# GpSimd's root and shift of the second normalisation, ahead of the maxima's parts of the same step

**Trace summary.** How to read it: one execution, slowest core, us unless ns; L and a number is a source line. 1 busy time by engine, 2 the same in 40 slices (tenths; PEclk the granted TensorE clock), 3 DMA queues, 4 the chain that set the end, 5 groups by cost and what they waited for, 6 DMA issues and landing times.

```text
span 2704.8 us, 46784 instructions
## 1 busy us (share of the span) xinstructions
PE 2668.0 (99%) x15969; PEld 2195.6 (81%) x15969; DVE 1946.2 (72%) x3175; ACT 1555.9 (58%) x2951; POOL 1658.9 (61%) x1868
## 2 busy tenths in 40 slices
PE   7899999999999999999999999999999999999998
PEld 6678888888888888888888888888888888888887
DVE  6977777777777777777777777777777777655554
ACT  5656565555655565565565656565555655544443
POOL 5756666666656666566666566666566666655554
PEclk8889999999999999999999999999999999999999
DMA  6434433444433443433444433444333442333332
GB/s 167 115 103 117 127 105 120 123 123 116 120 116 113 126 123 113 129 110 114 127 116 131 121 117 107 129 120 127 116 106 111 127 123 87 96 107 114 106 104 82
DMA packets 298324, 314.95 MB, mean 116 GB/s; under 512 B 22227, under 2 KB 269395, under 8 KB 298091
## 3 DMA queue, kind: packets, MB, share of 16 engines
q1 hardware_dynamic: 297899, 311.87, 39.4%
q10 hardware_dynamic: 192, 0.10, 0.0%
HBM read 277.86 MB, written 33.69 MB: 115 GB/s over the span
## 4 chain that ended last, share of the span: by engine, by line
PE 95%; DVE 2%; issue 1%; POOL 1%; DMA 0%; ACT 0%; SPq 0%; POOLq 0%; DVEq 0%; ACTq 0%
PE ps_s L729 26%; PE ps_t L729 26%; PE ps_o L763 25%; PE ps_s L826 4%; PE ps_t L838 4%; PE ps_a L805 2%; PE ps_a L807 2%; PE ps_m L609 1%; PE ps_m L638 1%; PE ps_m L627 1%; DVE negmax L1230 1%; PE ps_m L682 0%; PE ps_m L700 0%; DVE Pt_lo L1112 0%; PE ps_m L715 0%
## 5 line engine op out<-in xcount | busy, mean ns | idle before, releaser
L1027 DVE SCALAR_TENSOR_TENSOR hf<-hf,ps_s 128x512 f32<-128x512 f32 x512 | 351.3, 686 | 358.8 <-ACT hf L852 357.6
L1263 POOL TENSOR_TENSOR wg_lo<-stage_w,wg_hi 128x512 fp32r<-128x512 f32 x256 | 332.4, 1298 | 375.7 <-ACT wg_hi L865 374.2
L858 ACT ACTIVATE h_hi<-ps_t 128x512 fp32r<-128x512 f32 x512 | 306.5, 599 | 421.8 <-DVE ps_t L1034 421.8
L852 ACT ACTIVATE hf<-ps_s 128x512 f32<-128x512 f32 x512 | 306.7, 599 | 404.6 <-PE ps_s L729 404.6
L1039 DVE TENSOR_TENSOR h_lo<-ps_t,h_hi 128x512 fp32r<-128x512 f32 x512 | 353.3, 690 | 218.6 <-ACT h_hi L858 209.9
L763 PE MATMUL ps_o<-h_lo,wd_hi 128*128 128x512 f32 x1024 | 400.1, 391 | 0.0
L763 PE MATMUL ps_o<-h_hi,wd_hi 128*128 128x512 f32 x1024 | 398.5, 389 | 0.9 <-DVE h_lo L1039 0.9
L763 PE MATMUL ps_o<-h_hi,wd_lo 128*128 128x512 f32 x1024 | 398.4, 389 | 0.0
L1034 DVE TENSOR_TENSOR ps_t<-hf,ps_t 128x512 f32<-128x512 f32 x512 | 356.5, 696 | 54.8 <-PE ps_t L729 3.8
L1263 POOL TENSOR_TENSOR wd_lo<-stage_w,wd_hi 128x512 fp32r<-128x512 f32 x256 | 330.5, 1291 | 98.6 <-ACT wd_hi L865 98.6
L1005 ACT ACTIVATE Pt<-ps_t 128x512 f32<-128x512 f32 x512 | 305.4, 598 | 136.6 <-PE ps_t L838 127.9
(11 more groups left out here) (214 smaller groups left out, 4729.6 us busy)
## 6 DMA issues: line engine op xcount, KB each, us to landing
stage_w<-in_L_ffn_w_gate_dram SPq DMA_DIRECT2D x256, 256.0 KB, 2.8
stage_w<-in_L_ffn_w_up_dram SPq DMA_DIRECT2D x256, 256.0 KB, 3.2
stage_w<-in_L_ffn_w_down_dram SPq DMA_DIRECT2D x256, 256.0 KB, 2.8
KTs<-d_k SPq DMA_DIRECT2D x93, 256.0 KB, 5.0
cwb<-d_cw SPq DMA_DIRECT2D x64, 256.0 KB, 3.6
QTs<-d_q SPq DMA_DIRECT2D x186, 64.0 KB, 2.8
X<-in_x_dram SPq DMA_DIRECT2D x32, 256.0 KB, 4.6
d_k<-kT_hi SPq DMA_DIRECT2D x16, 512.0 KB, 4.3
```

The source lines that it names most:

```text
L852: act.activation(hf[:], ps_g[:], ACT.Tanh, scale=0.5).then_inc(tanh_done, 1)
L858: act.activation(h_hi[f % FC][:], ps_u[:], ACT.Copy).then_inc(hh_done, 1)
L1027: dve.scalar_tensor_tensor(out=hf[:], in0=hf[:], scalar=1.0, in1=ps_g[:], op0=ALU.add, op1=ALU.mult).then_inc(gate_done, 1)
L1263: pool.tensor_tensor(lo[:], raw_weights(n), hi[:].bitcast(F32), ALU.subtract).then_inc(wl_done, 1)
```

**Starting point.**

- median of 3 runs: 2706.04 us (2704.44 to 2706.84)
- the profiled execution's own time: 2707.02 us
- its span in the profile: 2704.8 us
- TensorE (PE) busy: 2668.0 us, 99%
- VectorE (DVE) busy: 1946.2 us, 72%
- GpSimd (POOL) busy: 1658.9 us, 61%
- ScalarE (ACT) busy: 1555.9 us, 58%
- mean granted TensorE clock: 0.988
- the chain that ended last: PE 95%; DVE 2%; issue 1%; POOL 1%

**Computes.**

```
def _layernorm(x, axis=-1, eps=1e-05):
    m = jnp.mean(x, axis=axis, keepdims=True)
    v = jnp.var(x, axis=axis, keepdims=True)
    return (x - m) / jnp.sqrt(v + eps)
...
# attention: 16 heads of 16, keys 256 from the context and 256 from memory
x = x + _L0_xattn_ref(_layernorm(x, axis=-1), fside_BxSxS_0, ctx_1024, ctx_1024, Wq, bq, Wk, bk, Wv, bv, Wp, bp)
# 8 experts of width 1024, every token through every expert, combined by two softmaxes
x = x + _L0_ffn_ref(_layernorm(x, axis=-1), w_router, w_gating, w_gate, w_up, w_down)
```

**Modification.** The block of step 12 that computes `rstd2` and `shift2` stands at the head of the loop over the steps, ahead of the block that splits the maxima. Its waits are the same, and no instruction is added or left out. Where step 12 has no maxima to split (turn 16) the order of instructions stays the same.

```diff
             def body(turn):
                 for step in range(STEPS):
+                    if step == 12 and turn.has(-1):
+                        turn.wait(pool, ve2_done, -1, 2)
+                        turn.wait(pool, x2_done, -2, QT)
+                        pool.tensor_tensor(rstd2[:], ve2[:], neg_half[:], ALU.pow).then_inc(rstd2_done.sem, 1)
+                        turn.wait(pool, rstd2_done, -1, 1)
+                        pool.tensor_tensor(shift2[:], mv2[:, :, 2], rstd2[:], ALU.mult).then_inc(shift2_done.sem, 1)
 
                     d, i = item_at(step, AHEAD - 1)
                     if turn.has(d) and i % 4 == 3:
...
-                    if step == 12 and turn.has(-1):
-                        turn.wait(pool, ve2_done, -1, 2)
-                        turn.wait(pool, x2_done, -2, QT)
-                        pool.tensor_tensor(rstd2[:], ve2[:], neg_half[:], ALU.pow).then_inc(rstd2_done.sem, 1)
-                        turn.wait(pool, rstd2_done, -1, 1)
-                        pool.tensor_tensor(shift2[:], mv2[:, :, 2], rstd2[:], ALU.mult).then_inc(shift2_done.sem, 1)
```

**Estimate beforehand.** The prediction took TensorE as the bound, busy 2668.0 of 2704.8 us. Of at most 2 x 2.0 = 4.0 us of its waits it took 2.8 us: 2706.0 - 2.8 = 2703.2 us, range 2701.0 to 2706.5.

**Outcome.** About level: a run takes 0.27% less time than it did.

The changed kernel takes 2697.66 us (median of 10 runs, 2695.55 to 2700.36) against 2705.88 us before (10 runs): 8.2 us less, ratio 0.9973 with a 95% interval of 0.9964 to 0.9981, which is 5.1 to 9.7 us. (The ratios of this document are estimated together with their intervals, and are not the quotient of the two medians.) The profiled execution took 2699.24 us, its span is 2697.1 us against 2704.8 us.

A forecast was written before the change was run, and what follows sets the result against it.

The forecast's parts named there:

- TensorE is the bound, so only its waits can give time back: Whole kernel: TensorE is busy 2668.0 us of a 2704.8 us span, 99%, so only its waits can give time back.
- The steady turns are free: Step 12 on GpSimd, steady turns: root and shift, 0.97 us, fit into 2.43 us of idle time, costing nothing.
- The gain lies in turns 1 and 2: Turns 1 and 2, before the expert products: shift earlier, ScalarE released almost 3 us earlier, shortening TensorE's two 2.0 us waits.
- At most 4.0 us: TensorE's two holes before it transposes the normalised tokens, turns 1 and 2: at most 2 x 2.0 = 4.0 us go.
- Part of it would be met again by the next wait on VectorE or the transfers: Behind TensorE's two holes: the next wait takes back part of the 4.0 us, so 2.8 us is taken.
- The way to a slower kernel: GpSimd, 16 turns: variance no earlier than the maximum, parts late by 1.0 us each, 2722 us; chance of slower 0.03.

**Why the prediction was too cautious.**

The main cause of the measured 8.2 us: with the root and the shift of the second normalisation first on GpSimd, ScalarE normalises almost 3 us earlier in turns 1 and 2 (95.91 instead of 98.66 us in turn 1), the only two where it had waited for them, and two waits of TensorE of 2.0 us each go. With the new order in these two turns alone the kernel took 2697.06 us against 2705.86 us, the whole gain; with it in all later turns alone 2705.67 us against 2705.59 us, nothing. About half of the gain, 4.0 us, is the waits. The rest, 3.9 us between the two traces, lies in stretches that hold neither wait, and TensorE's granted clock is the best supported cause of it: behind both waits TensorE now goes at 2.4 instead of 1.2 GHz.

- **TensorE is the bound, so only its waits can give time back.** Half right. Its busy time fell too, from 2668.0 to 2662.0 us, with the same instructions. At the lower clock busy time is longer, and that time can come back as well. Between the transposes of the twice normalised tokens (X2) in turn 2 and the first product of the experts' down projection it was 16.21 us before and 11.30 us after.
- **The steady turns are free.** Right. The root and the shift fit into GpSimd's idle time ahead of the parts of the row maxima, which shrank from 2.43 to 1.35 us and did not close.
- **The gain lies in turns 1 and 2, by way of the shift, ScalarE's normalisation, the split of the queries and the transposes of X2.** Right as a path, and both waits of 2.0 us left the list. In turn 1 ScalarE's normalisation moved from 98.66 to 95.91 us, but its split of the queries only from 99.66 to 98.83 us, as it then waited 1.85 us for TensorE's projection.
- **At most 4.0 us, for these are TensorE's two waits.** This is the step that failed. It counted a wait by its length alone and put what TensorE's clock gives back at nothing. From the transposes of X2 in turn 2 to the first down product the kernel took 17.8 us before and 14.1 us after, on the same instructions: 3.7 us that belong to neither wait. The mean granted clock there was 0.62 before and 1.00 after. The stretch behind turn 1's wait, up to the transposes of the attention's output in turn 2, gave another 1.7 us (33.0 to 31.3 us, clock 0.69 to 0.84), and 1.5 us of all this was lost again ahead of it, where the changed kernel had the lower clock and the kernel before had not. The gain of the new order in turns 1 and 2 alone is at least 5.4 us by its interval, so the cap does not hold.
- **Part of it would be met again by the next wait on VectorE or the transfers, so 2.8 us.** The forecast took off 1.2 us for this. The waits for VectorE's maxima did grow, from 4.0 to 6.7 us between 90 and 170 us, but what TensorE saved in busy time outweighed it, and the gain of 8.0 us at the first down product was still 8.0 us at the last.
- **The way to a slower kernel, parts of the maxima that come late by 1.0 us a turn.** It did not occur: in turn 1 VectorE had written the variance by 94.73 us, and the first part started at 96.53 us against 96.46 us.

How sure is the half that is put down to the clock? That the stretch behind turn 2's wait is short where the clock is up is seen in all eight traces. In two of them even the order and the wait were the same: 17.8 us at a clock of 0.62 in the kernel before, 15.5 us at 0.78 with the new order in the later turns alone. That idle TensorE in the two waits brings the clock down is shown by filling them. With ten useless matmuls in each wait and the old order on GpSimd, the mean clock of all 11 runs was 0.991 to 0.993, against 0.988 to 0.991 in the 17 runs of the kernel before beside them.

What this is worth in time is less sure. The kernel with both waits filled took 2703.14 us against 2705.86 us, ratio 0.9991 with an interval of 0.9982 to 1.0, so 0 to 4.9 us. The spans of 48 runs of the kernel before differ by 0.8 us for each 0.001 of the clock, which makes about 2 us of the rise from 0.9898 to 0.9922, while the two traces have 3.9 us. With 2 us for the clock and 4.0 us for the waits, 2 us of the gain would have no cause here. It stays open, too, why filling turn 1 as well raised the clock (0.9920 against 0.9910) and added nothing to the median (2.7 us for both, 2.6 us for turn 2 alone).

The direction of this agrees with the Trainium skill, "TensorE: Matmul & The Clock Gate", section "What's actually happening", by which the clock gate is set by how busy the engine has been recently. The section "Terms" of that page estimates the penalty as the time at the lower clock times one minus the ratio. For the 13.7 us at the lower level that the windows of the kernel before give from 150 to 170 us (5 x (1 - clock) x 2, summed) that is an estimate of 6.9 us. The trace has 3.7 us: TensorE's busy time in that stretch fell by 4.9 us, but its idle time grew from 1.6 to 2.8 us, as it now waits longer for VectorE. The measurement decides. In turn 1's projection, where TensorE was busy throughout, the same rule makes 1.7 us of 4.31 us at a mean clock of 0.60, an estimate too, and the trace has 1.5 us.

**What to carry to other kernels.**

A wait of TensorE is worth its own length and, where the row of the granted clock shows it at the lower level behind the wait, part of the stretch that follows: here up to 3.7 us behind a wait of 2.0 us. So lay the clock by windows beside the list of waits before a cap is put on the gain, above all in the opening stages. And where an engine runs in program order, put the operation whose input is ready, and for which another engine waits, ahead of the one that waits for its own input: here it cost nothing, as 0.97 us of work fitted into 2.43 us of idle time.

**What the runs showed of the hardware.**

The same time at the lower clock costs different amounts by where it falls. In the projection of turn 1 TensorE was busy throughout, and 3.4 us at the lower level (4.31 us at a mean clock of 0.60) made the same 46 products 1.5 us longer. Behind turn 2's wait some 13.6 us at the lower level (17.8 us at 0.62) cost 3.7 us against the kernel that had none. From the transposes of X2 in turn 1 to those of the attention's output in turn 2 the kernel before had about 10 us more at the lower level than the changed one (33.0 us at 0.69, 31.3 us at 0.84) and took 1.7 us longer. In windows of that stretch VectorE is busy for 4.97 of 5.00 us.

A wait of only 2.0 us can stand in front of a fall to 1.2 GHz. In the eight traces the wait of 2.0 us is open six times, and each time the clock fell within 2.4 us of its end. In the nine cases where it was closed (taken away by the new order) or filled with useless matmuls the clock fell 3 us behind that place at the earliest, and in two not at all up to the first down product. The fall is not tied to this wait alone: in the changed kernel the clock also fell at 96.1 us, behind two waits of 0.7 and 0.6 us.

The clock of one and the same program varies from run to run. Over the 48 runs of the kernel before its mean was 0.988 to 0.991, and the span went with it, from 2704.4 us on average at 0.988 to 2702.0 us at 0.991.
